# Local attention: probabilities divided on GpSimd ahead of their transposes, output made transposed

## The diff under test

The sums of the probabilities are taken by two reductions on VectorE, with two reciprocals; GpSimd multiplies the probabilities by them, one pass for each r, the first ahead of `rope` and the second behind it. The transposes, the matmul with the values and the projection follow one round later. That matmul now has the values stationary and gives the output transposed, heads along the partitions; ScalarE copies it straight to `oT`. The division on VectorE and the transposes of the output are gone, and so is the column of ones. The probabilities have two buffers, the values four, and the projection a bank of its own. Some waits are dropped or altered.

```diff
@@ buffers
-        v = sb("v", [P, 3, LH, LD + 1])
-        v_pair = sb("v_pair", [P, 16, LH, LD + 1])
+        v = sb("v", [P, 4, LH, LD])
+        v_pair = sb("v_pair", [P, 16, LH, LD])
-        prob, pT = sb("prob", [P, 2, LP, P]), sb("pT", [P, 2, LP * P])
-        rden = sb("rden", [P, LH])
-        o, oT = sb("o", [P, INNER]), sb("oT", [P, INNER])
+        prob, pT = sb("prob", [P, 2, 2, LP, P]), sb("pT", [P, 2, LP * P])
+        den, rden = sb("den", [P, 2, 2, LP]), sb("rden", [P, 2, 2, LP])
+        oT = sb("oT", [P, INNER])
-        fT = sb("fT", [P, 4 * P])
+        fT = raw[:, 0:4 * P]
@@ GpSimd
+                def norm_probs(n, r):
+                    m = l * NT + n
+                    pool.wait_ge(recip, 2 * m + 1 + r)
+                    part = prob[:, m % 2, r, :, :]
+                    pool.tensor_tensor(part, part, rden[:, m % 2, r, :].unsqueeze(2).to_broadcast([P, LP, P]), ALU.mult)\
+                        .then_inc(p_normed, 1)
-                pipeline(NT, [(rotate, 0), (rope, 0)])
+                pipeline(NT, [(rotate, 0), (norm_probs_0, 2), (rope, 0), (norm_probs_1, 2)])
@@ TensorE, shift_h and values
-                    pe.wait_ge(a_sb, max(l * NT, m - 3))
-                    pe.wait_ge(oT_sb, max(l * NT, m - 2))
@@ TensorE, score
-                    pe.wait_ge(pT_sb, 2 * m)
+                    pe.wait_ge(pT_sb, 2 * (l * NT if n < 2 else m - 1))
+                    pe.wait_ge(shifted, 2 * m)
@@ TensorE, turn_p
-                    pe.wait_ge(expd, 2 * m + 1 + r)
+                    pe.wait_ge(p_normed, 2 * m + 1 + r)
+                    pe.wait_ge(shifted, 2 * (l * NT + min(n + 1, NT - 1)) + 1 + r)
                     for c in range(LP):
-                        mm = pe.transpose(ps[:, T_S + r, P * c:P * c + P], prob[:, r, c, :], ident[:, :])
+                        mm = pe.transpose(ps[:, T_S + r, P * c:P * c + P], prob[:, m % 2, r, c, :], ident[:, :])
@@ TensorE, attend
-                    pe.wait_ge(o_sb, m)
+                    pe.wait_ge(oT_sb, m)
                     for c in range(LP):
-                        for r in range(2):
-                            for w in range(2):
-                                rhs = v[:, m % 3, 2 * c + r, :] if w else v_pair[:, slot, 2 * c + r, :]
-                                mm = pe.matmul(ps[64 * w:64 * w + 64, T_O + r, 65 * c:65 * c + 65],
-                                               pT[:, r, P * c + WIN * w:P * c + WIN * w + WIN], rhs,
+                        for w in range(2):
+                            for r in range(2):
+                                values_ = v[:, m % 4, 2 * c + r, :] if w else v_pair[:, slot, 2 * c + r, :]
+                                at = P * c + WIN * w
+                                mm = pe.matmul(ps[64 * r:64 * r + 64, T_O, at:at + WIN], values_, pT[:, r, at:at + WIN],
                                                start=True, stop=True)
-                def turn_o(n):
-                    m = l * NT + n
-                    pe.wait_ge(o_sb, m + 1)
-                    pe.wait_ge(v_sb, 3 * (l * NT + min(n + 2, NT - 1)) + 3)
-                    for c in range(4):
-                        mm = pe.transpose(ps[:, T_V, P * c:P * c + P], o[:, P * c:P * c + P], ident[:, :])
-                    mm.then_inc(oT_ps, 1)
@@ TensorE, project (now to bank T_W instead of part of T_H) and the order of the stages
-                    pe.wait_ge(hT_sb, l * NT + min(n + 4, NT))
-                pipeline(NT, [(qk, 1), (turn_p_0, 3), (turn_p_1, 3), (values, 1), (attend, 3), (turn_qk, 2),
-                              (shift_h, 0), (turn_o, 3), (score, 2), (project, 3)])
+                pipeline(NT, [(qk, 1), (turn_p_0, 4), (turn_p_1, 4), (values, 1), (attend, 4), (turn_qk, 2),
+                              (shift_h, 0), (score, 2), (project, 4)])
@@ ScalarE, copy_oT and the order of the stages
-                    act.wait_ge(oT_ps, m + 1)
+                    act.wait_ge(pv_ps, m + 1)
-                    act.copy(oT[:, :], ps[:, T_V, :]).then_inc(oT_sb, 1)
+                    act.copy(oT[:, :], ps[:, T_O, :]).then_inc(oT_sb, 1)
-                pipeline(NT, [(copy_raw_q, 1), (exps_1, 3), (copy_raw_k, 1), (copy_pT_0, 3), (copy_pT_1, 3), (copy_v, 1),
-                              (pair_v, 1), (square, 1), (copy_q, 2), (copy_hT, 0), (copy_oT, 3), (rnorms, 1),
+                pipeline(NT, [(copy_raw_q, 1), (exps_1, 3), (copy_raw_k, 1), (copy_pT_0, 4), (copy_pT_1, 4), (copy_v, 1),
+                              (pair_v, 1), (square, 1), (copy_q, 2), (copy_hT, 0), (copy_oT, 4), (rnorms, 1),
                               (exps_0, 2)])
@@ VectorE
-                    dve.wait_ge(pT_ps, 2 * m if r else max(0, 2 * m - 1))
+                    dve.wait_ge(pT_ps, max(0, 2 * m - 3 + r))
-                def divide(n):
-                    ...
-                    dve.reciprocal(r.unsqueeze(3), out[:, :, :, LD:LD + 1]).then_inc(recip, 1)
-                    ...
-                    dve.tensor_tensor(o[:, :].rearrange("p (c a d) -> p a c d", a=2, d=LD), out[:, :, :, 0:LD],
-                                      r.unsqueeze(3).to_broadcast([P, 2, 4, LD]), ALU.mult).then_inc(o_sb, 1)
+                def reciprocals(n):
+                    m = l * NT + n
+                    for r in range(2):
+                        dve.wait_ge(expd, 2 * m + 1 + r)
+                        dve.wait_ge(p_normed, max(0, 2 * m - 3 + r))
+                        dve.tensor_reduce(den[:, m % 2, r, :], prob[:, m % 2, r, :, :], AX, ALU.add).then_inc(totalled, 1)
+                        dve.wait_ge(totalled, 2 * m + 1 + r)
+                        dve.reciprocal(rden[:, m % 2, r, :], den[:, m % 2, r, :]).then_inc(recip, 1)
-                pipeline(NT, [(residual, 4), (unit_length, 2), (cosines, 1), (divide, 3), (copy_k, 2), (norm_squares, 1),
+                pipeline(NT, [(residual, 5), (unit_length, 2), (cosines, 1), (reciprocals, 3), (copy_k, 2), (norm_squares, 1),
                               (softmax_shift_0, 2), (softmax_shift_1, 2)])
```

More of the change, by code:

```diff
@@ L523, in local_transformer @@
         cen, hn = sb("cen", [P, 4, P]), sb("hn", [P, 4, P])
-        fT = sb("fT", [P, 4 * P])
+        fT = raw[:, 0:4 * P]
         gate, hid = sb("gate", [P, 2, 4 * P]), sb("hid", [P, 3, 4 * P])
         ab2 = sb("ab2", [P, 4, P])
-        T_H, T_QK, T_V, T_S, T_O = 0, 1, 3, 4, 6
+        T_H, T_QK, T_V, T_S, T_O, T_W = 0, 1, 3, 4, 6, 7
         F_H, F_T, F_A, F_G, F_Y = 0, 1, 2, 4, 6
@@ L543, in local_transformer @@
         scored, maxed, shifted, expd = sem("scored"), sem("maxed"), sem("shifted"), sem("expd")
-        pT_ps, pT_sb, pv_ps, recip, o_sb = sem("pT_ps"), sem("pT_sb"), sem("pv_ps"), sem("recip"), sem("o_sb")
-        oT_ps, oT_sb, wo_ps, a_sb = sem("oT_ps"), sem("oT_sb"), sem("wo_ps"), sem("a_sb")
+        pT_ps, pT_sb, pv_ps, recip, p_normed = sem("pT_ps"), sem("pT_sb"), sem("pv_ps"), sem("recip"), sem("p_normed")
+        totalled = sem("totalled")
+        oT_sb, wo_ps, a_sb = sem("oT_sb"), sem("wo_ps"), sem("a_sb")
         fh_ps, fmean, fscaled, fcen, fsqd, fvar, feps, frstd, fhn, fT_ps, fT_sb = (
@@ L550, in local_transformer @@
                                                        sem("ab2_sb"), sem("y_sb"))
-        N_TURN, N_SCALE, N_FFN_W, N_ZERO = 3, 6, 13, 7
+        N_TURN, N_SCALE, N_FFN_W, N_ZERO = 3, 6, 13, 5
         block = ctx.enter_context(nc.Block())
@@ L590, in _ @@
             pool.memset(A[:, 0:8, :], 0.0).then_inc(zeroed, 1)
-            pool.memset(v[:, :, :, LD:LD + 1], 1.0).then_inc(zeroed, 1)
-            pool.memset(v_pair[:, :, :, LD:LD + 1], 1.0).then_inc(zeroed, 1)
             pool.memset(eps4[:, :], EPS * P).then_inc(zeroed, 1)
@@ L596, in _ @@
             pool.wait_ge(zeroed, N_ZERO - 1)
-            pool.memset(v_pair[64:128, 0:8, :, 0:LD], 0.0).then_inc(zeroed, 1)
+            pool.memset(v_pair[64:128, 0:8, :, :], 0.0).then_inc(zeroed, 1)
             pool.wait_ge(zeroed, N_ZERO)
@@ L621, in rope, with norm_probs_0, norm_probs_1 @@
                     pool.tensor_tensor(t, t, t_sin[:, :], ALU.add).then_inc(roped, 1)
-                pipeline(NT, [(rotate, 0), (rope, 0)])
+                def norm_probs(n, r):
[4 more added lines that the diff above has]
+                        .then_inc(p_normed, 1)
+                def norm_probs_0(n):
+                    norm_probs(n, 0)
+                def norm_probs_1(n):
+                    norm_probs(n, 1)
+                pipeline(NT, [(rotate, 0), (norm_probs_0, 2), (rope, 0), (norm_probs_1, 2)])
                 def rsqrt(g):
@@ L757, in project @@
                     for c in range(4):
-                        mm = pe.matmul(ps[:, T_H, 2 * P:3 * P], oT[:, P * c:P * c + P], wo[:, c, :],
+                        mm = pe.matmul(ps[:, T_W, 0:P], oT[:, P * c:P * c + P], wo[:, c, :],
                                        start=(c == 0), stop=(c == 3))
                     mm.then_inc(wo_ps, 1)
```

(38 more changed lines are left out.)

## What the kernel has to compute

```python
h = shift_token(x)                                  # second half of each row from the token before
q, k, v = split(h @ wqkv)                           # 8 heads of 64
q, k = rotary_xpos(l2norm(q) * qs, l2norm(k) * ksc)
bk, bv = look_around(bk), look_around(bv)           # windows of 64: the own and the one before
sim = einsum('bhwid,bhwjd->bhwij', bq, bk)          # masked where causality or distance forbids
attn = softmax(sim, axis=-1)
o = einsum('bhwij,bhwjd->bhwid', attn, bv)
x = x + o @ wo                                      # a gated feed-forward block follows
```

## The kernel as it stood

| | whole run | attention stretch 840 to 860 us |
|---|---|---|
| profiled execution | 1660.75 us, span 1659.0 us | 20 us |
| TensorE matmuls busy | 77% | 19.44 us |
| TensorE weight loads busy | 55% | 13.30 us |
| VectorE busy | 67% | 16.58 us |
| ScalarE busy | 58% | 16.34 us |
| GpSimd busy | 44% | 10.46 us |
| granted TensorE clock | 0.892 | 1.00 |

### One profiled run, no edit

The page is one execution under the profiler, slowest core; times in us unless marked ns, Lnnn a source line. Parts: engine busy times, 40 slices in busy tenths (PEclk is TensorE's granted clock), DMA queues, the critical chain, the costliest instruction groups (busy, mean ns, idle before and its releaser), DMA issues. The chain is left out here.

```text
span 1659.0 us, 35800 instructions
## 1 busy us (share of the span) xinstructions
PE 1272.5 (77%) x11786; PEld 912.6 (55%) x11786; DVE 1112.0 (67%) x2688; ACT 969.0 (58%) x2343; POOL 728.2 (44%) x760
## 2 busy tenths in 40 slices
PE   5888875999999979799999997953222577778890
PEld 3666653666666645466666664531011466667880
DVE  3677664888888756588888874647876776684043
ACT  3666654788788633578887873325444556654340
POOL 4667666455445312444554541221122214541755
PEclk9899897999999999999999999986555779898995
DMA  2000002000000010000000000020030324325751
GB/s 61 2 2 2 2 2 64 2 2 2 2 2 2 1 30 1 15 2 2 2 2 2 2 2 1 1 66 8 26 96 25 104 67 144 114 88 169 215 170 51
DMA packets 58810, 64.31 MB, mean 39 GB/s; under 512 B 9885, under 2 KB 38663, under 8 KB 58631
## 3 DMA queue, kind: packets, MB, share of 16 engines
q1 hardware_dynamic: 54535, 53.63, 11.0%
q0 software_dynamic: 4096, 8.40, 1.6%
HBM read 46.10 MB, written 15.93 MB: 37 GB/s over the span
## 5 line engine op out<-in xcount | busy, mean ns | idle before, releaser
L612 POOL TENSOR_TENSOR lt_t_sin<-lt_raw,lt_rot 128x512 f32<-128x512 f32 x128 | 160.9, 1278 | 293.9 <-ACT lt_raw L824 277.1
L1699 ACT ACTIVATE re_add<-re_link 128x8 f32<-128x8 f32 x512 | 111.3, 217 | 164.8 <-DVE re_link L1893 159.7
L1893 DVE TENSOR_TENSOR_SCAN re_link<-re_mul,re_add 128x24 f32<-128x24 f32 x512 | 107.2, 209 | 75.5 <-ACT re_add L1699 43.9
L621 POOL TENSOR_TENSOR lt_t_cos<-lt_t_cos,lt_t_sin 128x1024 f32<-128x1024 f32 x64 | 151.7, 2370 | 9.2
L1497 PE MATMUL ps<-re_xgT,re_ring 128*128 128x128 f32 x736 | 114.8, 307 | 37.2 <-ACT re_xgT L1680 21.5
L852 ACT ACTIVATE lt_prob<-lt_prob 128x512 f32<-128x512 f32 x128 | 80.6, 630 | 100.4 <-DVE lt_prob L988 100.4
L670 PE MATMUL ps<-lt_wqkv,lt_hT 128*128 128x512 f32 x256 | 124.4, 609 | 9.0 <-ACT lt_hT L817 5.7
L1497 PEld LDWEIGHTS ps<-re_xgT,re_ring 128*128 128x128 f32 x736 | 102.7, 216 | 49.1 <-issue 48.8
L985 DVE TENSOR_REDUCE lt_mx<-ps 128x4 f32<-128x512 f32 x128 | 87.8, 686 | 40.6 <-PE ps L710 40.6
L1895 DVE TENSOR_TENSOR re_add<-re_link,re_z 128x8 f32<-128x8 f32 x512 | 96.0, 187 | 18.1 <-DVE re_link L1893 0.5
L1509 PE MATMUL ps<-Y,re_hid 128*128 x736 | 105.0, 291 | 1.3 <-ACT re_hid L1686 1.3
(11 more groups left out here) (278 smaller groups left out, 3445.4 us busy)
## 6 DMA issues: line engine op xcount, KB each, us to landing
re_ring<-re_pack_hbm SPq DMA_DIRECT2D x92, 256.0 KB
re_res_hbm<-re_res SPq DMA_DIRECT2D x20, 256.0 KB, 3.4
re_pack_hbm<-re_late SPq DMA_DIRECT2D x1, 2032.0 KB
X<-L_attn_x_dram SPq DMA_DIRECT2D x3, 512.0 KB, 3.9
lt_wqkv<-L_ffn_wqkv_dram SPq DMA_DIRECT2D x2, 768.0 KB, 4.8
out_dram<-X SPq DMA_DIRECT2D x3, 512.0 KB, 3.8
re_xg_hbm<-re_xg SPq DMA_DIRECT2D x1, 1472.0 KB, 13.2
re_ring<-L_ffn_W_dram SPq DMA_DIRECT2D x1, 1024.0 KB, 5.6
```

The costliest lines, as they stand in the source:

```text
L612: pool.tensor_tensor(t[:, :, :, to], u[:, :, :, frm], r[:, :, to].unsqueeze(2).to_broadcast([P, 2, LH, half]), ALU.mult)\
L621: pool.tensor_tensor(t, t, t_sin[:, :], ALU.add).then_inc(roped, 1)
L1699: act.activation(add[:, i % 2, t + 1, :, H_], link[:, i % 2, t, :, A_], ACT.Tanh).then_inc(h_sb, 1)
L1893: dve.tensor_tensor_scan(row[0], row[1], row[2], 0.0, ALU.mult, ALU.add).then_inc(linked, 1)
```

## On the chip

The kernel now needs 1.2% less time.

The changed kernel takes 1642.59 us (median of four runs, 1640.72 to 1644.08) against 1662.65 us for the kernel before (median of four runs, 1661.50 to 1673.25). The ratio is 0.9876 with a 95% interval of 0.9846 to 0.9906: 20 us faster, between 16 and 26.

A forecast was written before the change was run, and what follows sets the result against it. The prediction took an attention loop running mostly over ScalarE, not TensorE, as the bound. From 1662.95 us it took 14 us for the value copy and added 2 us at the layers' ends: 1651 us, range 1632 to 1670.

The forecast's parts named there:

- the three cases: Time of the whole kernel: faster by over 1% 0.33, within 1% 0.51, slower by over 1% 0.16.
- The loop over ScalarE: Attention loop, 9.64 us a tile: closes mostly over ScalarE's copies, then scores and VectorE's maxima and subtraction; TensorE not the bound.
- The gain from the value copy: Value copy in the attention loop: its 0.16 us wait goes; with copy overlap 0.22 us a tile, 14 us.
- they sit ahead of a score that waits for ScalarE anyway: Output's transposes on TensorE, 42.0 us: removing them wins nothing; if TensorE were the bound, about 1623 us.
- VectorE's and GpSimd's new work is free: Per tile, VectorE's added 0.9 us fits into 1.6 us free, GpSimd's 2.6 us into 4.3 us of waiting.
- The feared delay of the key copy: VectorE's 0.9 us delays key copy and scores; half of it unhidden gives 1680 us; slower by over 1% 0.16.
- The layers' ends: At each layer's end the longer pipeline costs about 1 us, 2 us in all.
- The sum: Whole kernel: 1662.95 - 14 + 2 = 1651 us, from the value copy's gain and the layers' ends.

## Review

### Why the prediction was right, and where it was not

The forecast was 1651 us (1632 to 1670), and the kernel takes 1642.59 us: inside the range, and faster by 1.2% where 0.7% was forecast. Of the three cases it was not the likeliest that came (within 1%, 0.51) but faster by over 1% (0.33).

The main cause of the measured outcome: the attention loop takes 9.32 us a tile, and took 9.63, over 64 tiles. The scores of a tile start when the later of two paths from the second-half exponential is done. ScalarE's path goes over the copies of the transposed probabilities, the value copy, the pair copies and the square to the query copy. TensorE's path goes from the same copies of probabilities over their matmul with the values, the transposes of queries and keys, the token shift and (before) the transposes of the output to the masks, which stand directly ahead of the scores. The change shortened both: the value copy starts 0.29 us earlier, and the output's transposes are gone.

| kernel | scores after the second-half exponential, us | one tile, us | whole, us |
|---|---|---|---|
| before | 5.69 | 9.63 | 1662.65 |
| before, three of four output transposes left out | 5.65 | 9.60 | 1666.07 (one run) |
| changed | 5.37 | 9.32 | 1642.59 |
| changed, four transposes put back behind the probability matmul | 5.65 | 9.59 | 1664.40 |
| the same four put back ahead of it | 5.37 | 9.32 | 1647.16 |
| changed, probability transposes wait for the next tile's exponential as before | 5.71 | 9.66 | 1677.57 |
| changed, four transposes behind and that wait | 5.71 | 9.66 | 1669.21 |
| changed, seven eighths of the division left out | 5.37 | 9.32 | 1644.11 (one run) |

The whole times carry, beside the loop, what the layers' ends and the other blocks did in those executions: with the probability transposes waiting as before, the end of layer 1 took 19.50 us and not 14.09, at a granted clock of 0.54 in its last 10 us. The loop is read from the time of one tile.

- **The loop over ScalarE.** The prediction said that exponential, copies, square, query copy, scores, maxima and subtraction close the loop, and that TensorE's high busy share is not the bound. The loop is there: from the scores to the next second-half exponential it is 3.94 to 3.95 us in every kernel of the table, so a tile is as long as the way to the scores. That TensorE's busy share is not the bound was right, and shown: in the changed kernel TensorE was busy with matmuls for 18.94 us from 840 to 860 us, and four transposes more, put where it waits, left a tile at 9.32 us. The Trainium skill, "Perfetto Trace Analysis", section "Identifying the Most-Contended Engine", says that matmul busy time is no good measure of how close TensorE is to its limit. This case's trace agrees, with these 18.94 of 20 us and the unchanged 9.32 us. That ScalarE's path alone leads to the scores was wrong; the failed step below tells of it.
- **The gain from the value copy.** The prediction took 0.22 us a tile, because the transposes of the probabilities no longer wait for the fresh exponential and the value copy no longer for its matmul. The mechanism was right and the size too small: the copy starts 1.95 us after the exponential, not 2.24, which is 0.29 us, and a tile won 0.32 us in all. With that wait alone put back a tile takes 9.66 us and the whole gain is gone.
- **The step that failed: "they sit ahead of a score that waits for ScalarE anyway".** The prediction gave the removal of the output's transposes no worth, and saw no TensorE time in the loop beside the scores and the 0.16 us for which the value copy waited. With four transposes put back, between the transposes of queries and keys and the token shift, a tile takes 9.59 us, and 0.27 of the 0.32 us are lost. The row read for that step, the weight load of the scores with 0.42 us of idle time put down to the query copy, hid it: the masks in TensorE's own order ended within 0.1 us of that moment. These lines of the timeline of the kernel before show it:

```profile
839.45 0.42 PEld L748 LDWEIGHTS ps<-lt_ident,lt_o 128*128 128x128 f32 x4
...
839.79 0.59 ACT L894 COPY lt_qT<-ps 128x512 f32<-128x512 f32 x1
...
839.95 0.59 PE L699 MATMUL ps<-lt_masks,lt_ident 128*128 128x512 bf16 x2
```

  The masks' matmul ends at 840.54 by the record, the query copy at 840.38, and the scores start at 840.47. Two paths tied within 0.1 us, and a row names one of them. Where the query copy holds the scores, they start 0.05 us after its end (median of the tiles, in the changed kernel and with three of the output's transposes left out of the kernel before); in the kernel before it was 0.09 us, so TensorE came last there, by some 0.04 us. Neither cause gives much alone: 0.04 us for the transposes taken out of the kernel before; the wait taken away with transposes in place leaves 9.59 us, 0.04 us as well. Together they give 0.32 us. The new form of the matmul with the values has no part in it: from its start to the transposes of queries and keys it is 1.08 us in both kernels.
- **VectorE's and GpSimd's new work is free.** Right, and shown: with one eighth of the sums and products a tile still takes 9.32 us. The two passes on GpSimd cost 2.1 us a tile, not the 2.6 taken. The feared delay of the key copy did not come: it starts 4.34 us after the exponential, and started 4.35 us after it.
- **The layers' ends.** 2 us were predicted, by the longer way of the last tile; from the last maximum to the feed-forward block it was 2.40 us more in each layer, 4.8 us in all, and by another way. It is not the division (14.09 us with all of it, 14.10 with one eighth) but TensorE's order: after the last scores one tile more goes through transposes, matmul with the values and projection, ahead of the last one.
- **The sum.** 14 us won and 2 us lost were predicted; 19.9 us won in 62 distances between tiles (9.30 and 10.63) and 4.8 us lost were measured, 15 us net. The rest of the 17 us between the profiled executions, and of the 20 us between the medians, stays open; the blocks around show 3 us of it. Runs of one kernel differ by 3 to 13 us, the longer ones mostly at a lower granted clock over the whole run (with the four transposes put back behind, 1658.83 us at 0.887 and 1669.36 us at 0.878). That the number came near was in part luck: the 14 us rest on the value copy alone, and a change with the same waits that had kept the output's transposes would have been forecast the same, where four transposes put back left 0.04 us a tile of the gain, some 3 us in all.

### What to carry to other kernels

Where a stage waits for a semaphore, look also at what the waiting engine had in front of that wait in its own order. If that ends within a tenth of a microsecond of the named releaser, there are two paths, and taking time out of one alone gives next to nothing (0.04 us of 0.32 here). Place decides, not quantity: four extra transposes cost 0.27 us a tile behind the matmul with the values and nothing ahead of it. A stage moved one round later can take its wait out of the loop (9.32 us a tile, and 9.66 with the wait put back), and costs one more tile's in-order chain at the end of each loop (2.40 us here).

### What the runs showed of the hardware that was not expected

- GpSimd multiplied 128x512 float32 by a factor per row and head in 1.043 us, where the rotary products of the same size took 1.279 us and the addition of 128x1024 took 2.363 us in the same kernel. The Trainium skill, "GPSIMD Engine Reference", section "3.1 Elementwise — side-by-side cycle accounting", gives about 2.6 cycles an element for an operation with two tensors; the difference of the last two times, 1.084 us for 512 elements more, agrees within 3% with that at the page's 1.2 GHz (an estimate from the page: 1.109 us), if product and addition cost alike. The pass with the repeated factor took 18% less than the rotary product; why was not tested.
- The granted clock at a layer's end differs between executions after like activity. With the probability transposes waiting as before, TensorE was busy 2.43 of the 5 us ahead of the fall, and from 998 to 1003 us the clock was 0.66; in the kernel before it was busy 2.41 of 5 us at the end of layer 1, and the clock stayed at 1.00. What sets it is left open. The first two stretches are of the former, the last two of the latter (the stretch, its length, busy time and instructions of PE, PEld, DVE, ACT and POOL, then the granted clock, the DMA share and GB/s):

```profile
993.00:998.00 5.00, 2.43 (x20) 1.82 (x22) 4.88 (x9) 2.50 (x5) 1.16 (x3) 1.00 0.00 0
998.00:1003.00 5.00, 4.61 (x69) 3.92 (x74) 1.35 (x3) 1.07 (x2) 2.02 (x2) 0.66 0.01 3
...
999.00:1004.00 5.00, 2.41 (x42) 1.83 (x41) 0.90 (x2) 1.78 (x4) 0.00 (x0) 1.00 0.01 3
1004.00:1007.00 3.00, 2.49 (x14) 1.79 (x13) 0.31 (x2) 0.84 (x1) 0.00 (x0) 1.00 0.00 0
```
